# Expert outputs in planes by lower and higher expert, loads released by marks, and sums by TensorE too

**Trace summary.** One profiled execution on the slowest core, in us unless ns is written; L12 is line 12 of the kernel. 1 busy time (PEld: TensorE's weight loads), 2 busy tenths in 40 slices (PEclk: granted clock), 3 DMA queues, 4 the chain that ended last, 5 costly groups with the idle time before them and its releaser, 6 DMA issues.

```text
span 878.9 us, 13888 instructions
## 1 busy us (share of the span) xinstructions
PE 756.0 (86%) x4182; PEld 413.8 (47%) x4183; DVE 611.2 (70%) x1006; ACT 358.6 (41%) x623; POOL 229.5 (26%) x224
## 2 busy tenths in 40 slices
PE   8689899999972998997999999999529999999910
PEld 5346465556641444443444444445226666666600
DVE  6876556666644569999989989995775555555546
ACT  5856234334323436455544654532703332333200
POOL 3113544544521002001211101021113444444300
PEclk9899999999995998998999999999859999999965
DMA  9963648875518401700531302354736733333269
GB/s 325 395 240 138 258 154 332 304 257 161 186 72 238 97 1 48 144 0 21 100 60 13 66 7 46 143 132 135 317 104 234 256 115 109 118 113 113 91 224 378
DMA packets 45242, 137.26 MB, mean 156 GB/s; under 512 B 5776, under 2 KB 5776, under 8 KB 41872
## 3 DMA queue, kind: packets, MB, share of 16 engines
q1 hardware_dynamic: 27824, 86.38, 27.2%
q0 software_dynamic: 17376, 50.34, 20.6%
HBM read 85.32 MB, written 51.38 MB: 156 GB/s over the span
## 4 chain that ended last, share of the span: by engine, by line
PE 71%; DVE 13%; DMA 6%; ACT 3%; issue 3%; SPq 1%; POOL 1%; DVEq 0%; POOLq 0%; ACTq 0%
PE bank L628 59%; PE bank L622 5%; PE bank L721 3%; DMA space<-xn_rows,slot_src 2%; DMA space<-y_rows 2%; PE bank L847 2%; PE bank L671 1%; DVE space L1548 1%; DVE space L1545 1%; DVE space L1338 1%; SPq L487 1%; DVE bst L1329 1%; DMA space<-x_in 1%; DMA y_rows<-space,slot_dst 1%; PE bank L781 1%
## 5 line engine op out<-in xcount | busy, mean ns | idle before, releaser
L628 PE MATMUL bank<-space 128*128 (+3 forms) x2958 | 580.9, 349 | 23.0 <-DVE space L1399 12.8
L628 PEld LDWEIGHTS bank<-space 128*128 128x128 f16 (+1 forms) x2958 | 273.0, 99 | 276.8 <-issue 30.7
L554 POOL DMA_INDIRECT y_rows<-space,slot_dst x78 | 85.8, 1100 | 159.1 <-DVE space L1459 158.5
L550 POOL DMA_INDIRECT space<-xn_rows,slot_src x78 | 81.7, 1047 | 126.0 <-PE bank L622 67.2
L1440 DVE TENSOR_TENSOR space<-bank,space 128x512 f16<-128x512 f32 x78 | 53.9, 691 | 82.7 <-ACT space L1027 82.7
L1032 ACT ACTIVATE space<-space 128x352 f32<-128x352 f32 x78 | 38.7, 496 | 154.5 <-DVE space L1446 154.5
L1446 DVE SCALAR_TENSOR_TENSOR space<-bank,space 128x352 f32<-128x352 f32 x78 | 40.9, 524 | 66.0 <-PE bank L628 63.5
L622 PE MATMUL bank<-ident,space 128*128 128x128 f32 x440 | 67.7, 284 | 11.7 <-DMA space<-xn_rows,slot_src 9.9
L1459 DVE TENSOR_SCALAR space<-bank,slot_gate 128x512 f32<-128x512 f32 x78 | 58.5, 750 | 18.6 <-PE bank L628 16.3
L1037 ACT ACTIVATE space<-bank 128x384 f16<-128x384 f32 x78 | 38.2, 489 | 71.5 <-PE bank L721 71.4
L1545 DVE SCALAR_TENSOR_TENSOR space<-space,cang 128x512 f32<-128x512 f32 x84 | 63.0, 751 | 5.5 <-ACT space L1118 3.3
(11 more groups left out here) (181 smaller groups left out, 737.6 us busy)
## 6 DMA issues: line engine op xcount, KB each, us to landing
space<-ffn_w SPq DMA_DIRECT2D x8, 1472.0 KB, 10.0
w_saved<-space SPq DMA_DIRECT2D x8, 1472.0 KB
space<-w_saved SPq DMA_DIRECT2D x8, 1472.0 KB, 8.7
xn_rows<-space SPq DMA_DIRECT2D x8, 1024.0 KB, 6.8
space<-y_rows SPq DMA_DIRECT2D x32, 256.0 KB, 6.4
space<-x_in SPq DMA_DIRECT2D x7, 1024.0 KB, 8.3
space<-att_w SPq DMA_DIRECT2D x12, 518.0 KB, 4.0
space<-y_rows POOLq DMA_DIRECT2D x6, 1024.0 KB, 9.2
```

Of the source, the lines that this page charges most:

```text
L550: gp.indirect_dma_start(dst, None, rows, bass.IndirectOffsetOnAxis(ap=index, axis=0)).then_inc(done, 16)
L554: gp.indirect_dma_start(y_rows, bass.IndirectOffsetOnAxis(ap=slot_dst[:, t:t + 1], axis=0), yo[:, t % 2], None).then_inc(y_st[t % 2], 16)
L628: last = pe.matmul(dst, a, b, start=(n == 0), stop=(n == len(terms) - 1))
```

**Timings so far.**

| what | value |
|---|---|
| time, median of 3 (range) | 881.02 us (879.1 to 882.88) |
| the profiled execution's own time, its span | 880.63 us, 878.9 us |
| granted TensorE clock, mean | 0.933 |
| PE, DVE, ACT, POOL busy | 86%, 70%, 41%, 26% of the span |
| chain that ended last | PE 71%, DVE 13%, DMA 6%, ACT 3%, issue 3% |
| read by DMA, written | 85.32 MB, 51.38 MB |

**Computes.**

```python
x = x + 0.5 * _L0_ffn_ref(_layernorm(x, axis=-1), ...)
x = x + _L0_attn_ref(_layernorm(x, axis=-1), ...)
x = x + 0.5 * _L0_ffn_ref(_layernorm(x, axis=-1), ...)

# _L0_ffn_ref
scores = xf @ gate_w.T + gate_b + bias
top_scores, top_idx = jax.lax.top_k(scores, TOP_K)
gates = jax.nn.softmax(top_scores, axis=-1)
comb = jnp.sum(jax.nn.one_hot(top_idx, E, dtype=gates.dtype) * gates[..., None], axis=1)
h = jax.nn.silu(jnp.einsum('td,ehd->teh', xf, w1) + b1)
y = jnp.einsum('teh,edh->ted', h, w2) + b2
out = jnp.einsum('ted,te->td', y, comb)
```

**Change tried.** The planes of `y_rows` are no longer by first and second choice but by the lower and the higher numbered expert of each token. Routing counts, for each plane and each tile of 128 tokens, how many slot tiles must have been scattered (`ready`), and SyncE waits for that count ahead of each load instead of for all tiles. The sums of the first chunk are done by TensorE with the identity, and read from PSUM by the statistics and the normalising, in two halves of two tiles. Of the sixteen tiles at the end VectorE sums the even ones, and TensorE (with a copy by ScalarE) the odd ones. The low parts of the first chunk are subtracted by VectorE instead of TensorE.

```diff
+FIRST_BANKS = (3, 5, 7, 4)
+SUM_BANKS = (0, 1, 3, 5, 2, 4, 7, 6)
...
+            def tiles_landed(k, n):
+                marks = [sp.value_load(ready[0:1, par, k, n:n + 1], min_val=16, max_val=32 * SLOT_TILES) for par in (0, 1)]
+                return lambda: [sp.wait_ge(y_st[par], marks[par]) for par in (0, 1)]
...
             group_in(0)
+            sp.wait_ge(s_ready, 1)
+            first_ready = [tiles_landed(k, TPC - 1) for k in (0, 1)]
+            for k in (0, 1):
+                first_ready[k]()
+                sp.dma_start(y_first[:, k], rows4(y_rows[k * T:(k + 1) * T, :], 0)).then_inc(yf_in[k], 16)
             slots_scattered(0)
-            for i in range(TPC):
-                sp.dma_start(y_first[:, :, i], y_rows[0:2 * T, :].rearrange("(k n p) d -> n p k d", k=2, p=P)[i]).then_inc(yf_in[i], 16)
...
+            sp.wait_ge(s_ready, 2)
+            last_ready = [[tiles_landed(k, 2 * q + 1) for q in range(NT // 2)] for k in (0, 1)]
+
+            def outputs_in(k, q):
+                last_ready[k][q]()
+                sp.dma_start(y_last[:, k, 2 * q:2 * q + 2],
+                             y_rows[k * T + q * PAIR:k * T + (q + 1) * PAIR, :].rearrange("(a p) d -> p a d", p=P)).then_inc(yl_in[q], 16)
+
+            def sum_out(n):
+                sp.wait_ge(f_act if n % 2 else f_sum, n // 2 + 1)
+                sp.dma_start(out[bass.ds(n * P, P), :], rows_last[n // TPC][:, n % TPC]).then_inc(f_out, 16)
+
+            for k in (0, 1):
+                for q in range(NT // 2):
+                    outputs_in(k, q)
+            for n in range(NT):
+                sum_out(n)
             slots_scattered(1)
-            for n in range(2 * TPC):
-                outputs_in(n)
-            for n in range(2 * TPC, NT):
-                outputs_in(n)
-                sum_out(n - 2 * TPC)
...
                 down(t + 1, 1, after)
                 ht(t + 2, 0)
+                if not ph:
+                    first_part(0, "x")
+                    first_part(0, 0)
+                    first_part(1, "x")
                 down(t + 2, 0, then)
+
+            def first_part(i, k):
+                if k == "x":
+                    pe.wait_ge(cg_in, 16)
...
+                    rows = group_rows[0][:, i]
+                else:
+                    pe.wait_ge(yf_in[k], 16)
+                    rows = y_first[:, k, i]
+                last = pe.matmul(bank[FIRST_BANKS[i]][:, :], ident[:, :], rows, start=k == "x", stop=k == 1)
+                if k == 1:
+                    last.then_inc(c_first, 1)
+
+            def first_rest():
+                first_part(0, 1)
+                first_part(1, 0)
+                first_part(1, 1)
+                for i in (2, 3):
+                    for k in ("x", 0, 1):
+                        first_part(i, k)
+
+            def last_sums():
+                for m in range(NT // 2):
+                    n = 2 * m + 1
+                    g, i = divmod(n, TPC)
...
+                    pe.wait_ge(yl_in[m], 32)
+                    products(bank[SUM_BANKS[m]][:, :],
+                             [(ident[:, :], a) for a in (rows_last[g][:, i], y_last[:, 0, n], y_last[:, 1, n])]).then_inc(f_pe, 1)
...
             slots(0)
+            first_rest()
...
             slots(1)
+            last_sums()
...
+            def last_rows(m):
+                n = 2 * m + 1
+                act.wait_ge(f_pe, m + 1)
+                act.activation(rows_last[n // TPC][:, n % TPC], bank[SUM_BANKS[m]][:, :], ACT.Copy).then_inc(f_act, 1)
...
+                seq(v.tensor_tensor(m1, m2, k1, ALU.is_gt))
+                seq(v.scalar_tensor_tensor(toks[:, :, :], m1.unsqueeze(1).to_broadcast([P, 2, NT]), -0.5, tokid2[:, :, :],
+                                           ALU.add, ALU.mult))
...
+                seq(v.tensor_scalar(posf, SC[:, E - 2:E], 63.5, 1.0 / P, ALU.add, ALU.mult))
+                seq(v.tensor_scalar(posf, posf, MAGIC, MAGIC, ALU.add, ALU.subtract))
+                seq(v.tensor_tensor(posf, posf, st8[:, E - 2:E].unsqueeze(2).to_broadcast([P, 2, NT]), ALU.add))
+                seq(v.tensor_scalar(hi_f, posf, 0.5, -0.25, ALU.mult, ALU.add))
+                seq(v.tensor_scalar(hi_f, hi_f, MAGIC, MAGIC, ALU.add, ALU.subtract))
+                seq(v.tensor_tensor(posf, posf, hi_f, ALU.subtract))
+                v.tensor_scalar(ready[:, 1], hi_f, 16.0, 16.0 * (SLOT_TILES // 2) * ph, ALU.mult, ALU.add)
+                v.tensor_scalar(ready[:, 0], posf, 16.0, 16.0 * (SLOT_TILES // 2 + 1) * ph, ALU.mult, ALU.add).then_inc(s_ready, 1)
...
+            def first_stats(i):
+                v.wait_ge(c_first, i + 1)
+                ch(v.bn_stats(bst[:, i], bank[FIRST_BANKS[i]][:, :]))
...
+            def first_chunk():
+                first_stats(0)
+                first_stats(1)
                 ch.wait()
+                moments(0, 2)
+                first_stats(2)
+                offset(NCH, 0, c_rstd, 0, 2)
+                first_stats(3)
+                ch.wait()
+                moments(2, TPC)
+                first_low(0)
+                first_low(1)
+                offset(NCH + 1, 0, c_rstd, 2, TPC)
+                first_low(2)
+                first_low(3)
...
-            for n in range(NT):
+            for n in range(0, NT, 2):
                 rows = rows_last[n // TPC][:, n % TPC]
...
-                v.wait_ge(yl_in[n], 32)
+                v.wait_ge(yl_in[n // 2], 32)
                 seq(v.tensor_tensor(rows, rows, y_last[:, 0, n], ALU.add))
                 v.tensor_tensor(rows, rows, y_last[:, 1, n], ALU.add).then_inc(f_sum, 1)
```

More of the change, by code:

```diff
@@ L122, in build @@
         lane16 = sb("lane16", [P, P], F16)
-        tokid16 = sb("tokid16", [P, 2, NT], F16)
+        tokid2 = sb("tokid2", [P, 2, NT])
+        toks = sb("toks", [P, 2, NT], F16)
+        ready = sb("ready", [P, 2, 2, NT], I32)
         power = sb("power", [P, TPC, 2])
@@ L232, in build @@
         x2_tail = lay([TPC, D])
-        y_last = Layout(lay.at)([2, NT, D])
+        y_last = Layout(-ATT)([2, NT, D])
         rows_last = [lg[1][:, g] for g in range(NCH - 1)] + [x2_tail]
@@ L334, in build @@
         cy_in = [sem("cy_in0"), sem("cy_in1")]
-        yf_in = [sem(f"yf_in{i}") for i in range(TPC)]
+        yf_in = [sem("yf_in0"), sem("yf_in1")]
+        c_first = sem("c_first")
         c_sum = sem("c_sum")
-        yl_in = [sem(f"yl_in{i}") for i in range(NT)]
+        s_ready = sem("s_ready")
+        yl_in = [sem(f"yl_in{i}") for i in range(NT // 2)]
+        f_pe = sem("f_pe")
+        f_act = sem("f_act")
         f_sum = sem("f_sum")
@@ L481, in _ @@
                 sp.dma_start(rows_last[g], rows4(x_rows, g)).then_inc(g_in[g], 16)
-            slots_scattered(1)
[L485 to L491, removed]
-            for n in range(2 * TPC):
-                outputs_in(n)
-            for n in range(2 * TPC, NT):
-                outputs_in(n)
-                sum_out(n - 2 * TPC)
-            for n in range(NT - 2 * TPC, NT):
-                sum_out(n)
+            sp.wait_ge(s_ready, 2)
[12 more added lines that the diff above has]
+                sum_out(n)
+            slots_scattered(1)
             sp.wait_ge(f_out, 16 * NT)
@@ L578, in root_of, with std_of @@
                 gp.tensor_tensor(root_, msq, power[:, :, :], ALU.pow).then_inc(c_pow, 1)
-            def std_of(n, par):
+            def std_of(n, par, lo=0, hi=TPC):
                 gp.wait_ge(c_var, n + 1)
-                gp.tensor_tensor(rstd[:, par, 0], nt4[:, 0], power[:, :, 0], ALU.pow).then_inc(c_pvar, 1)
+                gp.tensor_tensor(rstd[:, par, 0, lo:hi], nt4[:, 0, lo:hi], power[:, lo:hi, 0], ALU.pow).then_inc(c_pvar, 1)
             def add_out(c, i):
@@ L593, in _ @@
             slots(0)
+            for h in (0, 1):
+                std_of(NCH + h, 0, 2 * h, 2 * h + 2)
             for par in (0, 1):
                 gp.wait_ge(y_st[par], 16 * (SLOT_TILES // 2 + 1 - par))
-            std_of(NCH, 0)
             for k in (0, 1):
@@ L605, in _ @@
                 if p == 0 and c < NCH - 1:
-                    std_of(NCH + c + 1, 0)
+                    std_of(NCH + c + 2, 0)
                 if p == 1 and c + 2 < NCH:
@@ L613, in _ @@
             for g in range(NCH):
-                std_of(2 * NCH + g, g)
+                std_of(2 * NCH + 1 + g, g)
             slots(1)
@@ L771, in slots @@
                 ht(t + 2, 0)
+                if not ph:
+                    first_part(0, "x")
+                    first_part(0, 0)
+                    first_part(1, "x")
                 down(t + 2, 0, then)
+            def first_part(i, k):
+                if k == "x":
+                    pe.wait_ge(cg_in, 16)
+                    if FIRST_BANKS[i] == 7:
+                        pe.wait_ge(m_yo, SLOT_TILES - 2 + 3)
+                    rows = group_rows[0][:, i]
[16 more added lines that the diff above has]
+                    g, i = divmod(n, TPC)
+                    if i == 1 and g < NCH - 1:
```

(90 more changed lines are left out.)

**Effect.** The kernel now needs 3.0% less time.

| what | before | after |
|---|---|---|
| time, median (range) | 881.33 us (879.1 to 882.88) | 855.3 us (854.42 to 855.81) |
| ratio, 95% interval | | 0.970, 0.968 to 0.9719 |
| span of the profiled execution | 878.9 us | 853.2 us |
| granted TensorE clock, mean | 0.933 | 0.964 |

A forecast was written before the change was run, and what follows sets the result against it. TensorE was taken to bound the expert stages, standing still at their two ends. From 881 us, 11 us for the seam and 20 us for the end came off and 1 us was added: 851 us, range 843 to 862 us.

The forecast's parts named there:

- The bound, and what comes off the path: Both ends of the expert stages: TensorE bounds them but stands still there; early loads take scatter and load off both paths.
- The first seam, 11 us: Between first experts and attention: logits some 15 us behind the last product instead of 26, about 11 us saved.
- some 15 us behind the last product: First seam: where the logits were laid after the change, instead of 26 us behind the experts' last product.
- three of 0.6 to 0.86 us ahead of the first statistics: First seam: three fp32 products of 512 columns precede the first statistics, allowed 0.6 to 0.86 us.
- The end, 20 us: End of the kernel: sums shared by TensorE and VectorE, loads early; 17 to 23 us saved, say 20.
- the last product is done at 836.0 us: End of the kernel before: last product at 836.0 us, last sum at 874.2 us, span end at 878.9 us.
- the 14 to 21 us that were forecast: End of the kernel: TensorE sums eight tiles with 24 fp32 products in 14 to 21 us.
- the old 4.7 us: End of the kernel: the time from the last sum to the end of the span stays 4.7 us.
- 14 to 21 us for eight sums on TensorE beside 11 us for eight on VectorE: End of the kernel: both engines sum eight tiles each; the last tile is summed near 851 to 857 us.
- The added work, 1 us: Both routings: about ten small VectorE operations each, 0.2 us apiece, mostly in VectorE's waits; 1 us counted for both.
- The strongest way to the other side, 36 us from early loads that crowd the gathers of the last tiles: Last nine tiles, both stages: 6.6 us a tile instead of 4.6, 36 us, giving 887 us; slower had chance 0.03.
- The gather of 10.9 us: Measure for the crowding forecast: one gather under load took 10.92 us, giving 6.6 us a tile with two buffers.

**Why the prediction was right, and where its end term was not.**

The main cause of the measured 26 us is that the expert outputs are loaded back while the experts still run. With this early release alone (planes and marks as changed, sums and first chunk as before) the kernel took 859.8 us against 880.65 us, 21 of the 26 us. With everything but the release it took 889.56 us, and 884.27 us when the loads went by pairs of tiles: no gain at all, although the loads are as large as in the changed kernel (512 KB instead of 256 KB at the end). The sums by TensorE and the first chunk in halves add the other 4.5 us, and only on top of the release; taken back one at a time they cost 0.6 us and 2.0 us, and what the remaining 1.9 us are was not tried.

**The bound, and what comes off the path: right.** The prediction had TensorE standing still at both ends of the expert stages for scatter, load and sum. After the change no load of expert outputs is on the chain of waits at either end. What the loads had cost at the end is more than their wait: there the transfers set the pace, not the engine that sums. The rates of the DMA engines in 40 slices, before and then after:

```profile
GB/s 325 395 240 138 258 154 332 304 257 161 186 72 238 97 1 48 144 0 21 100 60 13 66 7 46 143 132 135 317 104 234 256 115 109 118 113 113 91 224 378
```

```profile
GB/s 314 396 275 134 250 129 328 337 264 157 261 137 111 161 0 53 146 1 10 113 56 20 63 13 21 71 221 144 218 197 219 155 218 116 118 111 112 298 280 209
```

Before, 8 MB of loads and 4 MB of stores all came behind the last scatter, at 378 GB/s in the last slice, and the end of the span came 35.4 us behind that scatter. Without the release, with loads by pairs and half of the sums on TensorE, it came 36.3 us behind it: with loads this late a second engine for the sums gained nothing. Released early, the loads run at 298 and 280 GB/s beside the last experts, where the kernel before moved about 100 GB/s.

**The first seam, 11 us: right in size.** The prediction laid the logits (the first products of the attention) some 15 us behind the last product of the experts instead of 26; measured were 14.2 us, and the logits came 11.2 us earlier. The way there was not the one it named: the chain runs over the second half of the chunk, through nine products of the sums (7.7 us), where it had put three of 0.6 to 0.86 us ahead of the first statistics, and what lies behind the nine took 6.4 us. As the 15 us were laid down and not added up from terms, that they came out so near is in part luck. Most of it is the loads: with these early and the first chunk as before, the logits came at 278.4 us, against 285.5 us before and 274.4 us after the whole change. The time between the logits and the second mixture stayed as it was, so the 11 us arrive there.

**The end, 20 us: mis-sized; it was 15.4 us.** The step that failed is "the last product is done at 836.0 us". The row it came from, on the chain of waits, is the last but one tile. From the last scatter the chain goes back along GpSimd's own queue to the scatter of that tile, with 2.50 us of "issue" between the two, and so leaves out the products of the last tile. The timeline of the kernel before has them, with VectorE's step behind them and the scatter that waited 2.73 us for it:

```profile
837.60 2.11 PE L628 MATMUL bank<-space 128*128 x9 [1.26 <-DVE space L1451]
839.75 0.75 DVE L1459 TENSOR_SCALAR space<-bank,slot_gate 128x512 f32<-128x512 f32 x1 [2.29 <-PE bank L628]
840.78 0.97 POOL L554 DMA_INDIRECT y_rows<-space,slot_dst  x1 [2.73 <-DVE space L1459]
```

The products end at 839.7 us, so the old end was 39.2 us long, not 42.9 us: 3.7 of the 4.6 us by which the term was off. The other 0.9 us lie in the new end, 23.8 us where the forecast comes to 22.9 (42.9 less 20), and there two sizes moved in opposite ways. The 24 products of TensorE's sums took 20.6 us, the upper end of the 14 to 21 us that were forecast: each is two records of 0.43 us, 0.86 us, not the 0.6 us that was read as the middle of a list of records. The Trainium skill ("TensorE: Matmul & The Clock Gate", section "Wait — 56ns, not 53.3ns?") gives 215.7 ns from start to start for back-to-back matmuls of 512 columns at the full clock; four times that, as an estimate for an fp32 product, is 0.863 us, and the trace agrees with 0.86 us. And the time from the last sum to the end, which the forecast left at the old 4.7 us, shrank: the last copy ended at 850.6 us and the span at 853.2 us, 2.6 us.

**What the sums by TensorE are worth: not foreseen.** The prediction counted 14 to 21 us for eight sums on TensorE beside 11 us for eight on VectorE and asked nothing of this split. With all sixteen sums on VectorE the kernel took 855.91 us against 855.3 us: a sum costs TensorE 2.58 us and VectorE 1.3 us, so that an even split waits for TensorE as long as VectorE would need for all of them. With ten sums on VectorE and six on TensorE it took 851.08 us.

**The added work, 1 us: about that much was lost, but not to the added work.** In the second mixture the products of the second tile start 7.4 us behind those of the first instead of 6.1 us, and with 0.1 us of rounding these are the 1.4 us lost there. VectorE's eight operations for the marks are not the cause; the timeline of VectorE after the change:

```profile
641.05 0.18 DVE L1497 TENSOR_SCALAR space<-space 128x32 f32<-128x32 f32 x1
...
642.45 0.17 DVE L1504 TENSOR_SCALAR ready<-space 128x32 int32<-128x32 f32 x1
...
642.78 0.69 DVE L1511 TENSOR_TENSOR space<-bank,space 128x512 f16<-128x512 f32 x1
```

They end at 642.6 us. VectorE's first step for the experts behind them (the low f16 part of the gathered rows) starts at 642.8 us instead of 654.1 us, 11.3 us earlier, just as the logits did. What differs is the clock. The windows of TensorE's first products of the second mixture before, and then after (us, busy time of PE, PEld, DVE, ACT and POOL, granted clock, DMA share, GB/s):

```profile
658.00:659.00 1.00, 1.00 (x19) 0.93 (x18) 0.42 (x1) 0.00 (x0) 0.00 (x0) 1.00 0.00 0
```

```profile
647.00:648.00 1.00, 1.00 (x6) 0.94 (x5) 0.42 (x1) 0.00 (x0) 0.00 (x0) 0.50 0.04 8
648.00:649.00 1.00, 1.00 (x29) 0.94 (x28) 0.10 (x1) 0.86 (x2) 0.46 (x1) 0.50 0.00 0
```

Before, the granted clock was full 3 us behind the first product (655.0 us); after, it was still at half, 1.2 GHz, 5 us behind it (643.7 us). The run with the early release alone has the same eight operations, and there the clock was full 3 us behind the first product again. Its chain of waits, first and second tile:

```profile
646.93 3.29 PE bank L643 x12
...
653.48 1.79 PE bank L643 x12
```

That is 6.6 us, so about 0.9 of the 1.4 us go with the clock; what the other 0.5 us are stays open.

**The strongest way to the other side, 36 us from early loads that crowd the gathers of the last tiles: did not come.** The windows of the last stretch of the second mixture, before and then after:

```profile
800.00:836.00 36.00, 35.95 (x219) 21.73 (x217) 18.91 (x31) 11.25 (x23) 12.72 (x13) 1.00 0.29 100
```

```profile
789.00:829.00 40.00, 38.62 (x232) 23.04 (x231) 20.73 (x34) 11.81 (x24) 13.72 (x14) 1.00 0.90 302
```

The DMA engines went from 100 to 302 GB/s, and the tiles kept their pace: from the second tile to the last product 178.6 us before and 178.2 us after. The gather of 10.9 us that the forecast took as its measure ran in the first mixture (90.6 to 101.5 us), while the DMA engines moved 248 GB/s on average. Beside the last gathers here, from 788 to 812 us, they moved 223 to 356 GB/s, and TensorE waited for none of them: the mean rate does not explain those 10.9 us, and what does was not tried. One scatter near the end was slow: with the early release alone it took 7.1 us, where the last scatter before took 2.7 us, and VectorE's last tile waited for it:

```profile
825.39 7.06 DMA y_rows<-space,slot_dst
```

That cost some 0.4 us at the very end: VectorE's sums began at 833.2 us there, 1.1 us behind the last product, against 0.7 us in the run with all sums on VectorE, whose last tile did not wait.

Terms as measured: 11.2 us in the seam, 15.4 us at the end, and 1.4 us lost at the start of the second mixture, with some tenths elsewhere: 25.7 us of the span, against the 30 us that were forecast.

**What to carry to other kernels.**

A stage whose outputs are sorted by producer can be read back before it ends: order the consumer's data by the last producer, count the marks where the sort is done, and wait for these counts instead of for everything. No run tried the marks without the new order, so what the order alone is worth is not shown. Hand a second engine a part of a job by its price for one piece, not by halves: 2.58 us against 1.3 us a sum asks for about one in three. And take the end of an engine's work from that engine's timeline; the chain of waits follows one branch only.

**What the runs showed of the hardware that was not expected.**

An fp32 product with the identity over 512 columns costs 0.86 us at the full clock, in two records of 0.43 us; after an idle stretch nine such products took 11.0 us instead of 7.7 us, since the granted clock began at 0.50.

The granted clock can fall to half behind a short gap after long dense work: in the changed kernel it was 1.00 until 274 us and 0.55 from 274 to 276 us, when the logits began. Ahead of the fall, TensorE had run the nine products of the sums and then only the transposes, 2.1 of 6 us busy from 268 to 274 us.
